# The first stage of an eight-core kernel rewritten: its sums, sort, threshold, loads and order of work

**Profiler page.** One profiled execution on the slowest core, in us unless ns is written; L12 is line 12 of the kernel. 1 busy time (PEld: TensorE's weight loads), 2 busy tenths in 40 slices (PEclk: granted clock), 3 DMA queues, 4 the chain that ended last, 5 costly groups with the idle time before them and its releaser, 6 DMA issues. The chain is left out here.

```text
span 828.9 us, 16526 instructions; the slowest of 8 cores (823.2 to 828.9 us)
## 1 busy us (share of the span) xinstructions
PE 611.9 (74%) x5928; PEld 391.2 (47%) x5952; DVE 637.4 (77%) x1333; ACT 441.0 (53%) x938; POOL 477.4 (58%) x526
## 2 busy tenths in 40 slices
PE   3000066898999999898999999996636978697795
PEld 1000023556565656565665656564413445465463
DVE  3999957888889888989889898987568665653445
ACT  0010034776767687777767677875225656364221
POOL 3633878778787869687787878691044514320000
PEclk9555578999999999999999999998668799899798
DMA  5810000010241041105102410101023000000000
GB/s 127 215 18 0 0 1 23 25 29 18 58 121 46 2 137 43 45 25 155 36 11 66 113 45 2 47 3 44 1 71 100 1 1 1 1 2 1 1 1 13
DMA packets 34368, 34.14 MB, mean 41 GB/s; under 512 B 6512, under 2 KB 26736, under 8 KB 34288
## 3 DMA queue, kind: packets, MB, share of 16 engines
q1 hardware_dynamic: 33424, 32.49, 14.5%
q10 hardware_dynamic: 864, 0.61, 0.2%
HBM read 21.81 MB, written 0.26 MB: 27 GB/s over the span
## 5 line engine op out<-in xcount | busy, mean ns | idle before, releaser
L755 POOL TENSOR_TENSOR stack_rn<-stack_ss,all_neg_half 128x8 f32<-128x8 f32 x96 | 168.1, 1751 | 53.7 <-DVE stack_ss L994 52.9
L761 POOL TENSOR_TENSOR stack_t<-stack_qn,stack_sinq 128x256 f32<-128x256 f32 x192 | 144.0, 770 | 10.6 <-DVE stack_qn L999 8.9
L810 ACT COPY early_QT<-stack_tr_ps 64x256 f32<-64x256 f32 x192 | 70.4, 367 | 65.0 <-PE stack_tr_ps L876 63.4
L864 PE MATMUL stack_q_ps<-early_wqk,stack_XT 128*128 128x512 f32 x192 | 100.4, 626 | 4.5 <-DVE stack_qn L999 3.2
L994 DVE TENSOR_REDUCE stack_ss<-stack_sq 128x8 f32<-128x512 f32 x96 | 65.3, 680 | 15.6 <-ACT stack_sq L795 15.6
L999 DVE SCALAR_TENSOR_TENSOR stack_qn<-stack_rn,stack_q_ps 128x512 f32<-128x512 f32 x96 | 65.4, 682 | 8.1 <-POOL stack_rn L755 8.0
L1007 DVE TENSOR_TENSOR stack_t<-stack_qn,stack_cosq 128x512 f32<-128x512 f32 x96 | 66.2, 699 | 4.6 <-PE stack_tr_ps L876 3.4
L889 PE MATMUL stack_s_ps<-early_KT,early_QT 128*64 128x64 f32 x1536 | 56.1, 227 | 17.2 <-ACT early_PT L824 11.5
L853 PE MATMUL stack_y_ps<-all_first_ident,all_X 128*128 128x128 f32 x4 | 1.3, 441 | 89.8 <-SPq L724 88.9
L876 PE MATMUL stack_tr_ps<-all_first_ident,stack_t 128*128 128x128 f32 x384 | 61.4, 283 | 7.1 <-DVE stack_t L1011 3.8
L766 POOL TENSOR_TENSOR stack_t<-stack_t 128x512 f32<-128x512 f32 x36 | 49.8, 1384 | 21.6 <-DVE stack_t L1007 19.8
(11 more groups left out here) (323 smaller groups left out, 1505.3 us busy)
## 6 DMA issues: line engine op xcount, KB each, us to landing
stack_V<-stack_V SPq DMA_DIRECT2D x24, 384.0 KB, 3.5
early_wqk<-in_wqkv SPq DMA_DIRECT2D x12, 512.0 KB, 6.6
early_wv<-in_wqkv SPq DMA_DIRECT2D x6, 512.0 KB, 9.5
early_wo<-in_wo SPq DMA_DIRECT2D x6, 512.0 KB, 10.9
early_w<-in_w SPq DMA_DIRECT2D x6, 341.0 KB, 10.2
stack_V<-stack_V SPq DMA_DIRECT2D x24, 64.0 KB, 3.2
early_w<-in_w SPq DMA_DIRECT2D x6, 192.0 KB, 7.4
late_moe_w_g<-in_moe_w_g SPq DMA_DIRECT2D x1, 1024.0 KB, 9.9
```

What stands on the lines that cost most here:

```text
L755: pool.tensor_tensor(rn[:, n, :], ss[:, n, :], neg_half[:, 0:8], ALU.pow).then_inc(rn_made.sem, 1)
L761: last = pool.tensor_tensor(o, x, s, ALU.mult)
L810: copy(QT[rows, 2 * g:2 * g + 2, 4 * t:4 * t + 4, h, :], tr_ps[rows, 0:2, :].rearrange("p c (w x) -> p c w x", x=W))
L864: mm(bank(step, n)[:], hT(n % 2), wqk[:, p, n // 2].rearrange("p c n -> p (c n)"), start=True, stop=True) \
```

**Starting point.**

| | before |
|---|---|
| median of 3 runs | 830.38 us |
| profiled execution, its time | 830.8 us |
| its span, slowest core | 828.9 us |
| spans of the 8 cores | 823.2 to 828.9 us |
| granted TensorE clock, mean of each core | 0.889 to 0.891 |
| PE busy | 611.9 us (74%) |
| DVE busy | 637.4 us (77%) |
| ACT busy | 441.0 us (53%) |
| POOL busy | 477.4 us (58%) |

**Task.**

```python
def entmax15(x):                     # over the 16 scores of one head
    x = x / 2.0
    x = x - jnp.max(x, axis=-1, keepdims=True)
    xs = -jnp.sort(-x, axis=-1)
    k = jnp.arange(1, 17)
    cum, cumsq = jnp.cumsum(xs, -1), jnp.cumsum(xs * xs, -1)
    mean = cum / k
    ss = cumsq - cum * mean
    tau = mean - jnp.sqrt(jnp.clip((1.0 - ss) / k, 0.0))
    k_star = jnp.sum((tau <= xs).astype(jnp.int32), -1, keepdims=True) - 1
    return jnp.square(jnp.clip(x - jnp.take_along_axis(tau, k_star, -1), 0.0))

mask = jnp.tril(jnp.ones((t, e)), k=-1)
x = (y_de * mask).reshape(c, t, 16, 8)
q, k_, v = x @ Wq.T + bq, x @ Wk.T + bk, x @ Wv.T + bv
scores = jnp.einsum('cthd,ctgd->cthg', q, k_) / e ** 0.5
out = jnp.einsum('cthg,ctgd->cthd', entmax15(scores), v)
# ... then layernorm(y_de + out), the input of the six layers
```

**Change tried.**

- The first products are laid out (d, g, h) and the second ones (g, h, d), so that each can be summed over its leading axis. VectorE forms all eight, in four buffers. TensorE sums them by matmuls with the identity as the fixed operand, accumulating in PSUM; VectorE halves some of them first by additions (`SCORE_FOLDS`, `MIX_FOLDS`), and the scores of the last tile wholly. The residual X is one more such matmul.
- The two tiles of each sequence's second half need no mask and are loaded and projected first. The projection's bias is a matmul of one row of ones with one row of bias; ScalarE copies the results out of PSUM.
- The sort is another network of ten steps: it compares 512 pairs per partition in four steps (one `max` and one `min` each), 256 in three, 384 in two and 448 in one. Rows that a step leaves alone are copied by ScalarE.
- Sorted values are turned round so that the 16 of a head lie side by side. The running sums are two scans over 1024 elements, in which a table of 0 and 1 (`runs`) restarts the sum at each head. The threshold is the largest of `min(tau_k, xs_k)`, in place of a count and a selection.
- TensorE runs 8 matmuls of 128 columns at the start, and 16 of 256 columns after the root, whose results are not used.
- GpSimd keeps only the clearing of buffers and the power for the norm. Bias and weights have semaphores of their own. The norm is applied by four `tensor_scalar` instructions that read PSUM. The host permutes the columns of the weights and the bias to match.

The lines that replace the body of `head_mixer`; what they replace is shown above. Left out: the semaphores and the views of the sort's later steps.

```diff
     H, D = 16, 8
     G = H
     CH = TILES
+    EARLY = tuple(j for j in range(CH) if j % HALVES)
+    ORDER = EARLY + tuple(j for j in range(CH) if not j % HALVES)
+    SCORE_FOLDS = {ORDER[0]: 0, ORDER[1]: 0, ORDER[2]: 1, ORDER[3]: 3}
+    MIX_FOLDS = {ORDER[0]: 0, ORDER[1]: 0, ORDER[2]: 1, ORDER[3]: 2}
+    BUFFERS = CH
+    WARM = (8, 16)
     SCALE = 0.5 / float(E) ** 0.5
     QKV = 3 * E
     R = CH * H
     with Core(nc, "mix") as m:
         ident = first["ident"]
+        own = lambda name, table, source, shape: Tables(m, name, a, {table: (source, shape, F32, False)})
+        weight, masking = own("weight", "w", "mix_w", [QKV]), own("masking", "mask", "mix_mask", [E])
+        counts = Tables(m, "counts", a, {"inv_count": ("inv_count", [G], F32, True), "neg_count": ("neg_count", [G], F32, True)})
+        w, mask, invk, negk = weight["w"], masking["mask"], counts["inv_count"], counts["neg_count"]
+        bias = m.sb("bias", [QKV])
+        ones = m.sb("ones", [P])
+        runs = m.sb("runs", [R, G])
         xm = m.sb("xm", [CH, E])
         xT = m.sb("xT", [CH, P])
         qkv = m.sb("qkv", [CH, QKV])
+        S, U, V = (m.sb(n, [G, R]) for n in ("S", "U", "V"))
+        Z, C1, C2, C3 = (m.sb(n, [R, G]) for n in ("Z", "C1", "C2", "C3"))
         top, tau = m.sb("top", [R]), m.sb("tau", [R])
+        prod = [m.sb(f"prod{i}", [H * G * D]) for i in range(BUFFERS)]
         scrap = m.sb("scrap", [1])
         stats = m.sb("stats", [CH, 6])
         mv = m.sb("mv", [CH, 2])
         veps = m.sb("veps", [CH])
         rstd = m.sb("rstd", [CH])
+        xT_ps = [m.ps(f"xT_ps{j}", [512]) for j in range(CH)]
         qkv_ps = [m.ps(f"qkv_ps{j}", [512]) for j in range(CH)]
+        S_ps = [bank[:, 0:G * H] for bank in qkv_ps]
+        o_ps = [bank[:, 0:E] for bank in qkv_ps]
...
+        folds = sum(SCORE_FOLDS.values()) + sum(MIX_FOLDS.values())
+        SORT, STEPS = 20, 11
...
         block = m.block()
+        def network():
+            for p in (1, 2, 4, 8):
+                k = p
+                while k:
+                    if k == p:
+                        v = lambda t, z, p=p: t[:].rearrange("p (b z l) r -> p b z (l r)", z=2, l=p)[:, :, z, :]
+                        rest = None
...
+                    yield v, rest
+                    k //= 2
+        def places():
+            src, dst = S, U
+            for n, (v, rest) in enumerate(network()):
+                yield n, src, dst, v, rest
+                src, dst = dst, (V if dst is U else U)
+        def reduced(j):
+            return SCORE_FOLDS[j] < D.bit_length() - 1
         @block.sync
         def _(sp):
+            view = lambda half: (X[:].rearrange("p (b h) e -> p b h e", h=HALVES)[:, :, half, :],
+                                 a["x"].rearrange("(b h p) e -> p b h e", p=P, h=HALVES)[:, :, half, :])
+            sp.dma_start(*view(1)).then_inc(early_landed, 16)
+            sp.dma_start(*view(0)).then_inc(late_landed, 16)
+            for table in (masking, counts):
+                table.fetch(sp)
             for signal in signals:
                 sp.sem_inc(signal.sem, signal.start)
+            sp.wait_ge(late_landed, 16)
+            counts.wait(sp)
             fetch_later(sp)
         @block.gpsimd
         def _(pool):
+            pool.memset(ones[:], 1.0).then_inc(ones_made, 1)
+            pool.memset(neg_half[:], -0.5).then_inc(half_made, 1)
+            pool.memset(runs[:], 1.0).then_inc(runs_made, 1)
+            pool.wait_ge(runs_made, 1)
+            pool.memset(runs[:, :, 0:1], 0.0).then_inc(runs_made, 1)
             zeroed.clear(pool)
+            pool.wait_ge(half_made, 1)
             pool.wait_ge(*var_made(0, 1))
             pool.tensor_tensor(rstd[:], veps[:], neg_half[:, 0:TILES], ALU.pow).then_inc(rstd_made.sem, 1)
         @block.scalar
         def _(act):
             first.fetch(act)
+            act.dma_start(bias[0:1, :], a["mix_bias"]).then_inc(bias_landed, 16)
+            weight.fetch(act)
+            for n in range(CH + 1):
+                if n < CH:
+                    act.wait_ge(*xT_made(0, n + 1))
+                    nc.scalar.copy(xT[:, ORDER[n], :], xT_ps[ORDER[n]][:, 0:P]).then_inc(xT_kept.sem, 1)
+                if n:
+                    act.wait_ge(*qkv_made(0, n))
+                    nc.scalar.copy(qkv[:, ORDER[n - 1], :], qkv_ps[ORDER[n - 1]][:, 0:QKV]).then_inc(qkv_kept.sem, 1)
+            for n, j in enumerate(ORDER):
+                if reduced(j):
+                    act.wait_ge(*S_made(0, n + 1))
+                    nc.scalar.copy(S[:, :, j * H:(j + 1) * H], S_ps[j].rearrange("p (g h) -> p g h", g=G)).then_inc(S_kept.sem, 1)
+            kept = 0
+            for n, src, dst, v, rest in places():
+                if rest is not None:
+                    act.wait_ge(*sort_step(0, 2 * n))
+                    if kept:
+                        act.wait_ge(*rows_kept(0, kept))
+                    nc.scalar.copy(rest(dst), rest(src)).then_inc(rows_kept.sem, 1)
+                    kept += 1
+            act.wait_ge(*z_made(0, 1))
+            nc.scalar.activation(C2[:], Z[:], ACT.Square).then_inc(squared.sem, 1)
+            act.wait_ge(*summed(0, 1))
+            nc.scalar.activation(C3[:], C1[:], ACT.Square).then_inc(sum_squared.sem, 1)
+            for b in range(B):
+                own = slice(b * R // B, (b + 1) * R // B)
+                act.wait_ge(*delta_made(0, b + 1))
+                nc.scalar.activation(C3[:, own, :], C3[:, own, :], ACT.Sqrt).then_inc(root_made.sem, 1)
         @block.tensor
         def _(pe):
+            mm = nc.tensor.matmul
+            def warm(times, ap):
+                for _ in range(times):
+                    mm(xT_ps[ORDER[-1]][:, 0:ap.shape[-1]], ones[:], ap, start=True, stop=True)
+            pe.wait_ge(ones_made, 1)
+            warm(WARM[0], ones[:])
+            first.wait(pe)
+            for n, j in enumerate(ORDER):
+                if j in EARLY:
+                    pe.wait_ge(early_landed, 16)
+                else:
+                    pe.wait_ge(*masked(0, 1))
+                nc.tensor.transpose(xT_ps[j][:, 0:P], X[:, j, :] if j in EARLY else xm[:, j, :], ident[:]).then_inc(xT_made.sem, 1)
+                if n == 0:
+                    pe.wait_ge(bias_landed, 16)
+                mm(qkv_ps[j][:, 0:QKV], ones[0:1, :], bias[0:1, :], start=True, stop=False)
+                if n == 0:
+                    weight.wait(pe)
+                pe.wait_ge(*xT_kept(0, n + 1))
+                mm(qkv_ps[j][:, 0:QKV], xT[:, j, :], w[:], start=False, stop=True).then_inc(qkv_made.sem, 1)
+            for n, j in enumerate(ORDER):
+                if reduced(j):
+                    pe.wait_ge(*pairs_made(0, n + 1))
+                    terms = D >> SCORE_FOLDS[j]
+                    for d in range(terms):
+                        last = mm(S_ps[j], ident[:], prod[n % BUFFERS][:, d * G * H:(d + 1) * G * H],
+                                  start=(d == 0), stop=(d == terms - 1))
+                    last.then_inc(S_made.sem, 1)
+            pe.wait_ge(*S_kept(0, sum(reduced(j) for j in ORDER)))
+            pe.wait_ge(runs_made, 2)
+            pe.wait_ge(*root_made(0, 1))
+            warm(WARM[1], runs[:].rearrange("p r g -> p (r g)")[:, 0:2 * P])
+            for n, j in enumerate(ORDER):
+                mm(o_ps[j], ident[:], X[:, j, :], start=True, stop=False)
+                pe.wait_ge(*pairs_made(0, CH + n + 1))
+                terms = G >> MIX_FOLDS[j]
+                for g in range(terms):
+                    last = mm(o_ps[j], ident[:], prod[(CH + n) % BUFFERS][:, g * E:(g + 1) * E], start=False, stop=(g == terms - 1))
+                last.then_inc(o_made.sem, 1)
         @block.vector
         def _(dve):
             tt = nc.vector.tensor_tensor
             ts, red, fused = nc.vector.tensor_scalar, nc.vector.tensor_reduce, nc.vector.scalar_tensor_tensor
+            fold, link = Chain(dve, fold_step, 0), Chain(dve, dve_step, 0)
+            def product(n, in0, in1, out, folds, total=None):
+                ops = [lambda: tt(out, in0, in1, ALU.mult)]
+                size = H * G * D
+                for k in range(folds):
+                    size //= 2
+                    lo, hi = (prod[n % BUFFERS][:, size * z:size * (z + 1)] for z in range(2))
+                    if total is not None and k == folds - 1:
+                        lo, hi = (half.rearrange("p (g h) -> p g h", g=G) for half in (lo, hi))
+                    ops.append(lambda lo=lo, hi=hi, k=k: tt(lo if total is None or k < folds - 1 else total, lo, hi, ALU.add))
+                for op in ops[:-1]:
+                    fold(op())
+                ops[-1]().then_inc(pairs_made.sem, 1)
+            masking.wait(dve)
+            dve.wait_ge(late_landed, 16)
+            both = lambda t: t[:].rearrange("p (b h) e -> p b h e", h=HALVES)[:, :, 0, :]
+            tt(both(xm), both(X), bc(mask[:], 1, CH // HALVES), ALU.mult).then_inc(masked.sem, 1)
```

(147 more changed lines are left out.)

31 lines of the change are left out of this document (removed).

**Effect.** The edit saved 3.7% of the run time.

The kernel takes 799.88 us (797.09 to 800.63) where the one before took 830.27 us (829.43 to 831.38), 4 runs each: a ratio of 0.9627, 95% interval 0.9601 to 0.9653. The prediction was 800 us.

What follows compares the result with a forecast made beforehand. VectorE, almost never idle until the mixer ends at about 105.3 us, was taken as the bound. Gains of 10, 9 and 12 sum to 31 us, less 2 for waits, plus 1 or so for warm clock: 800 us, 792 to 810.

Steps and rivals of the forecast that it cites:

- two small terms: At the mixer's end and the stack's start: 2 us lost to new engine waits, 1 or so regained by a warm clock.
- the three parts: VectorE's chain before: scores until 37.1 us, sort and threshold to 75.9, second products, residual and norm to 105.3; gain 31 us.
- the 2 us taken off for waits: Deduction of 2 us from the summed gain of 31 us, for new waits between engines.
- the 1 us for a warm clock: At the stack's start, a TensorE clock already warm was to give back 1 us or so.
- Second products: Last part of the mixer's chain, with residual and norm: 17.5 us against 29.3, a gain of 12.
- the tail: What follows the second products' multiplications and folds at the mixer's end: some 5 us.
- Sort and threshold: Middle part of the mixer's chain, 38.9 us before: sort about 11.5, threshold about 18.5, together 30, a gain of 9.
- The scans: Two running-sum instructions in the threshold, put at 1.2 to 2.4 us each.
- Scores: First part of the mixer's chain: sort to begin near 27 us instead of 37.1, a gain of 10.
- TensorE's columns: Some 8,700 columns before the sort: 30 us at the low clock, about 18 if it rises on the way.
- The dummy products: Unused TensorE products in the mixer, to raise the granted clock ahead, as some 7 us of work did in the stack.
- The way to end slower: In the long stack, more TensorE work makes the throttle grant less, swallowing the 30 us: 834 us; slower had chance 0.03.

**Why the prediction was right.**

**The cause of the 30 us is a shorter chain on VectorE in the first stage, with nothing given back.** From 13.3 us on VectorE was busy almost without a gap until the stage's result was written at 105.3 us; it is written at 75.1 now, after 56.0 us of VectorE's work in place of 86.8, and from there to the end both kernels take 723.7 us on their slowest cores. The prediction argued this way, and the time, 799.88 us against 800 forecast, follows from it. Inside, the reason given for the scores and the effect of the first dummy products did not hold, and two small terms were not there. That the total came so close is partly luck: the three parts were forecast at 31 us and gave 30.2, the scores 1.7 less than forecast and the two others 0.9 more, and the 2 us taken off for waits and the 1 us for a warm clock, which no run shows, brought the sum to 30.

**Second products, forecast to gain 12 us: gained 12.4.** Of the 17.5 us forecast for them, 12.4 for products and additions and 5 for the tail, they took 12.1 and 4.8 (the forecast spoke of four additions; there are three, and 12.4 is the sum with three). Runs divide the gain. With the kernel before keeping all four tiles on VectorE, this part took 29.55 us, so losing GpSimd's help cost 0.25. With the operands then read side by side it took 23.1, so the stride was worth 6.5 us: a product of 2048 elements took 3.91 us strided (scores 256 bytes apart, values 32 bytes apart) and 2.29 us side by side. The remaining 6.2 us, to 16.9, are TensorE's sums and what else changed in the tail: with those sums alone given to VectorE, as repeated halvings, the kernel took 808.6 us and this part 24.4. The prediction had blamed the stride and GpSimd together for 5.9 us a product, and had the layout right. The Trainium skill, "SBUF — State Buffer", section "Door 1: The DMA port swizzle", notes that accesses run at full bandwidth while they stay in a 16-byte line and pay on each crossing to another; these two durations agree: of values side by side four lie in one such line, of those 32 or 256 bytes apart one.

**Sort and threshold, forecast to gain 9 us: gained 9.5.** This split is read from the trace; no run took single steps of it back. The sort takes 11.0 us, forecast at 11.5 (14.1 before), with no wait for ScalarE's copies of the untouched rows over 0.2 us, and the threshold 18.4, forecast at 18.5 (24.8 before). The scans were put at 1.2 to 2.4 us each for 1024 elements and took 2.29 and 2.27, near twice an addition of that size (1.22). Writing the sorted values turned round took 1.88, where the sum had 1.22 for every pass. Selecting the threshold by a maximum and forming sums by scans replaced fifteen additions, 5.1 us together, and two strided reductions of 1.86 us.

**Scores, forecast to gain 10 us: gained 8.3, by a part of the reason given.** Products started at 9.3 us as forecast (15.2 for VectorE before). The sort was forecast to begin near 27 us on the argument that TensorE's columns bound it; it began at 28.8, and TensorE did bound it: VectorE waited 4.5 us for the last sums. But TensorE's sums were not what shortened this part. With all first sums on VectorE the kernel took 798.7 and 799.7 us, the same. What shortened it is the start, 5.9 us earlier, and a maximum, its scaling and a subtraction, 3.4 us ahead of the sort (33.67 to 37.06) that had no term in the forecast of this part. The maximum is gone, since the largest value is the first of the sorted ones; the scaling and the subtraction now follow the sort (0.20 and 1.88 us). The products and sums themselves gained nothing: they took 18.5 us for three tiles beside GpSimd before (15.20 to 33.67), and 19.5 for four now, 4.5 of it the wait. VectorE alone forms a product in 2.29 us, where one took 5.39 beside GpSimd, but it forms one more: with all four tiles on VectorE and nothing else changed, the kernel before needed 1.9 us more from its first product to the sort. TensorE's columns were put at 30 us at the low clock and 18 if it rose on the way; the clock stayed low until about 20 us, and the last sum ended at 28.3.

**The dummy products, forecast to raise the clock ahead: half wrong.** The second group did: the granted clock was 0.51 from 50 to 55 us (mostly the 1.2 GHz level) and 1.00 (2.4 GHz) from 55 to 75, and the first tile's sum took 3.84 us, against 6.50 with the dummies left out. The first group did not, on seven of eight cores: most projections took 1.65 us, and 0.91 on the eighth core, whose sort began 7.4 us earlier. With both groups left out the kernel took 802.5 us in one run, so they are worth a few us at most and a warm TensorE is not the cause of the gain. With four more dummies in front of the wait for the weights, every core ran its last three projections at 0.91 us and the sort began at 22.1 to 24.5 us in place of 28.8; the kernel took 796.1 us, with an interval that overlaps that of the changed kernel.

**A warm start for the next stage, forecast to give back 1 us: gave nothing.** From 75 to 80 us the granted clock was 0.54 on the slowest core, after TensorE had worked 1.57 us of the 5 before, while the norm ran on the other engines. The time from X, the stage's result, to the end is the same, 723.7 us. The 2 us taken off for new waits between engines were not there either: outside the scores VectorE waited 2.3 us in pieces of 0.4 to 1.2, where it had waited 3.2 before. In the scores it waited 9.0 us, but those lay inside the forecast of 27 us for their end.

**The way to end slower, that more work on TensorE lowers the clock in the long stack, did not happen.** On all eight cores the granted clock from 200 to 500 us, in the stack of six layers, was 1.00 before and after.

**What to carry to other kernels.**

- Find the engine that has no gaps up to a point where everything waits, divide its time at two or three marks, and price each part by instruction lengths of the same size already in the trace. The total came within 1 us here, though one part was off by 1.7 and for another reason than the one given. List what each part will no longer contain, too: a maximum with its scaling and subtraction, 3.4 us together, was overlooked here.
- Before giving a share of elementwise work to GpSimd, time it with that share taken away: here 23.2 us of GpSimd's work in the second products saved VectorE 0.25 us, and 12.5 us in the first ones 1.9, since GpSimd's work slowed VectorE's own. And lay out the operand so that the innermost index is adjacent in memory: 3.91 us became 2.29.
- Moving sums from VectorE to TensorE paid where TensorE's clock was high and VectorE hardly waited for it (7.5 us in the second products; 5.2 in the first ones on the core with the high clock); at the low clock the same step was worth nothing. Look at single cores: one with a high clock shows what the others could do.

**What was not expected of the hardware.**

- VectorE's `tensor_scalar` on 16 elements, 0.17 us long in the kernel before, took 6.66 us beside two GpSimd memsets of 3.5 us each and ended together with them, within 0.05 us, when all products of that kernel were given to VectorE. On five of the eight cores it took 3.2 us and ended with the first memset. The `tensor_tensor` of 512 elements that was under way when the first long memset began (9.46 to 10.15 us, the memset from 9.74) took its usual 0.69. The Trainium skill, "SBUF — State Buffer", section "Who interferes with whom", says that `tensor_scalar` can enter a mode that needs the port pair shared with GpSimd and then waits for the whole of the other's instruction; these rows agree, and on three cores the wait went on through a second memset.
- In the kernel before, three equal products on VectorE beside GpSimd took 3.91, 8.90 and 4.94 us. The first, which began 0.05 us before GpSimd's own product of 11.35 us, took no longer than without GpSimd (3.91). The 8.90 fell on a stretch in which GpSimd finished that product and did its first additions.
- TensorE was busy for 18.8 of the first 20 us on the slowest core at the low speed, and the eighth core, whose first 4.9 us look the same row by row, ran at the high one from then on until its sums were done. What decides between them stays open.
